# Eleven products of a zero tile on TensorE, and another order of the calls in the queues, in an attention and state-space kernel

### What is the reference?

```python
# layer 0: attention over the tokens of one image
xn = group_norm(x, gamma, beta)                       # 8 groups
q, k, v = split(w_qkv @ xn, 3)
out = v @ softmax(q.T @ k * C ** -0.5).T
x = x + w_proj @ out + b_proj
# layer 1: a state-space block (Mamba 2) over the 256 tokens
u = layernorm(x over channels) * norm_g + norm_b
z, xBC, dt = split(u @ in_w.T)
dt = softplus(dt + dt_bias)
xs, B, C = split(silu(causal_conv_4_taps(xBC) + conv_b))
state_t = state_(t-1) * exp(dt_t * A) + dt_t * x_t * B_t     # 4 heads, 16 x 32 state
y = rms_norm((state_t . C_t + D * xs) * silu(z)) * rms_w
out = y @ out_w.T
gate = sigmoid(se2 @ relu(se1 @ mean_over_tokens(out)))
return x + out * gate
```

### What does the change do?

Eleven products of the zero tile with itself (128 x 128 with 128 x 512, bf16) come to PE's queue: three of hold_attention into bank 2, six of hold_scan into bank 1, two of hold_output into bank 0. Nothing reads what they write. Each stands behind a wait that keeps it from writing a bank still in use. Beside that, calls change places in the queues of PE, ACT, DVE and POOL; what each call issues and waits for stays the same. SP's queue, its transfers and those that ACT issues stay as they are. In the diff a line with a sign is a call taken out or put in, and the others show where it stands.

```diff
 POOL
             masked_decay(1, 2)
+            masked_decay(1, 3)
             rms_rstd(0, 0)
-            masked_decay(1, 3)
             wide_decay(1)
 ACT
             keys_copy(0)
-            late_constants()
             values_copy(0)
...
             probT_copy(0, 0)
+            probT_copy(0, 1)
             softmax(1, 0)
-            probT_copy(0, 1)
+            late_constants()
             probT_copy(1, 0)
...
             layer_affine(0)
-            h_copy(0)
             conv_tanh(0, 0)
             conv_tanh(0, 1)
             dt_exp(0)
+            gate_tanh(0)
             c_copy(0)
-            gate_tanh(0)
             layer_affine(1)
+            h_copy(0)
+            h_copy(1)
             conv_tanh(1, 0)
             dt_exp(1)
-            h_copy(1)
             decays(0, 0)
             decays(0, 1)
             conv_tanh(1, 1)
+            c_copy(1)
             decays(0, 2)
-            gate_tanh(1)
             chunk_state(0)
             decays(0, 3)
-            c_copy(1)
+            gate_tanh(1)
             square(0, 0)
 DVE
             layer_scale(1, 1)
+            dt_magnitude(0)
             conv_silu(0, 0)
-            dt_magnitude(0)
             conv_silu(0, 1)
             softplus(0, 0)
             softplus(0, 1)
+            gate_silu(0)
             softplus(0, 2)
             softplus(0, 3)
             softplus(0, 4)
-            gate_silu(0)
...
             softplus(0, 9)
+            softplus(0, 10)
             dt_argument(1)
-            softplus(0, 10)
             weights()
             dt_magnitude(1)
             token_inputs(0)
-            conv_silu(1, 0)
             softplus(1, 0)
             softplus(1, 1)
             softplus(1, 2)
-            weigh(0, 0)
             softplus(1, 3)
             softplus(1, 4)
             softplus(1, 5)
+            softplus(1, 6)
+            softplus(1, 7)
             state_inputs(0)
+            conv_silu(1, 0)
+            conv_silu(1, 1)
+            weigh(0, 0)
+            softplus(1, 8)
             weigh(0, 1)
             weigh(0, 2)
-            conv_silu(1, 1)
-            softplus(1, 6)
-            softplus(1, 7)
+            softplus(1, 9)
+            softplus(1, 10)
+            weigh(0, 3)
             gated(0, 0)
-            softplus(1, 8)
-            softplus(1, 9)
             carried(0)
             gate_silu(1)
-            softplus(1, 10)
-            weigh(0, 3)
-            token_inputs(1)
+            mask_products(1)
             sum_of_squares(0, 0)
-            mask_products(1)
             gated(0, 1)
             weigh(1, 0)
+            token_inputs(1)
             state_inputs(1)
...
             weigh(1, 2)
+            gated(1, 0)
             weigh(1, 3)
             carried(1)
-            gated(1, 0)
             gated(1, 1)
 PE
+            def hold_clock(where):
+                mm(where[:, :], busy[:, 0:128], busy[:, :], start=True, stop=True)
+            def hold_attention(i):
+                pe.wait_ge(s_prob, K)
+                hold_clock(ps_excited)
+            def hold_scan(i):
+                pe.wait_ge(s_wconv, 1)
+                hold_clock(ps_tapped)
+            def hold_output(i):
+                pe.wait_ge(s_zg, PAIRS)
+                hold_clock(ps_se)
...
             transpose_prob(0, 1)
+            hold_attention(0)
             attend(0, 0)
             transpose_prob(1, 0)
             attend(0, 1)
             conv_weights()
             transpose_prob(1, 1)
+            hold_attention(1)
             attend(1, 0)
-            transpose_h(0)
             attend(1, 1)
             transpose_u(0)
-            weights()
+            hold_scan(0)
+            hold_attention(2)
+            transpose_h(0)
             convolve(0)
             project_dt(0)
+            weights()
+            hold_scan(1)
+            hold_scan(2)
             project_z(0)
+            hold_scan(3)
+            hold_scan(4)
             transpose_u(1)
+            hold_scan(5)
             transpose_h(1)
             products(0)
...
             chunk_output(0, 0)
+            products(1)
             chunk_output(0, 1)
+            carried(0)
             chunk_output(0, 2)
-            carried(0)
-            products(1)
+            segment_sums(1, 0)
+            out_project(0, 0)
+            chunk_output(0, 3)
             transpose_s(1)
-            out_project(0, 0)
-            segment_sums(1, 0)
-            chunk_output(0, 3)
             segment_sums(1, 1)
+            out_project(0, 1)
             segment_sums(1, 2)
-            out_project(0, 1)
             chunk_state(1)
...
             chunk_output(1, 3)
+            hold_output(0)
             out_project(1, 0)
+            hold_output(1)
+            out_project(1, 1)
             squeeze(0)
-            out_project(1, 1)
             transpose_out(0, 0)
             transpose_out(0, 1)
             excite(0)
             squeeze(1)
-            excite(1)
             transpose_out(1, 0)
             transpose_out(1, 1)
+            excite(1)
```

### What does the profiler show before the change?

How to read it: one execution, slowest core, us unless ns; L and a number is a source line. 1 busy time by engine, 2 the same in 40 slices (tenths; PEclk the granted TensorE clock), 3 DMA queues, 4 the chain that set the end, 5 groups by cost and what they waited for, 6 DMA issues and landing times.

```text
span 57.4 us, 1020 instructions
## 1 busy us (share of the span) xinstructions
PE 48.9 (85%) x326; PEld 34.3 (60%) x326; DVE 35.2 (61%) x140; ACT 25.1 (44%) x66; POOL 18.9 (33%) x44
## 2 busy tenths in 40 slices
PE   0999899898999698559999999999999999994500
PEld 0335487758879495268988533668834666783300
DVE  0066813971997983782696079872867858346540
ACT  0621853879735507790000488793014743231300
POOL 5910699800053080000079100000798060044000
PEclk9999999999999999975555999999999999999995
DMA  0690000000000000000000000000000000000022
GB/s 0 186 307 3 0 0 0 0 0 0 0 0 0 11 6 0 0 0 0 0 0 0 0 0 0 0 6 11 0 0 0 0 0 0 0 0 0 0 91 91
DMA packets 868, 1.02 MB, mean 18 GB/s; under 512 B 96, under 2 KB 736, under 8 KB 864
## 3 DMA queue, kind: packets, MB, share of 16 engines
q1 hardware_dynamic: 576, 0.53, 3.1%
q10 hardware_dynamic: 288, 0.45, 2.1%
HBM read 0.71 MB, written 0.26 MB: 17 GB/s over the span
## 4 chain that ended last, share of the span: by engine, by line
PE 73%; DVE 7%; ACT 6%; issue 4%; POOL 4%; POOLq 1%; ACTq 0%
PE bank L1018 13%; PE bank L982 10%; PE bank L914 6%; PE bank L836 6%; PE bank L1003 5%; PE bank L1061 4%; PE bank L886 4%; PE bank L1057 4%; PE bank L995 3%; PE bank L899 3%; PE bank L1040 2%; ACT half_t L412 2%; PE bank L937 2%; PE bank L1030 1%; POOL grs L255 1%
## 5 line engine op out<-in xcount | busy, mean ns | idle before, releaser
L289 POOL TENSOR_SCALAR_AFFINE_SELECT am<-a 128x512 f32<-128x512 f32 x8 | 5.2, 679 | 8.8 <-DVE a L649 8.8
L1018 PE MATMUL bank<-am,after 128*128 128x512 f32 x16 | 7.8, 609 | 0.1
L430 ACT ACTIVATE decay<-bank 128x512 f32<-128x512 f32 x8 | 4.7, 593 | 4.3 <-PE bank L1018 4.2
L982 PE MATMUL bank<-uc,conv_w 64*128 64x256 f32 x32 | 5.6, 505 | 0.5 <-ACT uc L402 0.5
L689 DVE TENSOR_TENSOR att<-decay,gm 128x512 f32<-128x512 f32 x8 | 5.5, 697 | 0.2
L836 PE MATMUL bank<-busy 128*128 128x512 bf16 x12 | 4.5, 534 | 1.4 <-POOL busy L236 1.4
L412 ACT ACTIVATE half_t<-bank,half_bias 128x256 f32<-128x256 f32 x4 | 1.9, 470 | 8.4 <-PE bank L982 8.4
L284 POOL TENSOR_TENSOR lrs<-lve,minus_half 128x2 f32<-128x2 f32 x4 | 2.7, 691 | 7.6 <-DVE lve L585 7.6
L304 POOL TENSOR_TENSOR yrs<-yve,minus_half 128x2 f32<-128x2 f32 x4 | 3.1, 782 | 5.7 <-DVE yve L723 5.7
L982 PEld LDWEIGHTS bank<-uc,conv_w 64*128 64x128 f32 x32 | 4.2, 257 | 1.1 <-issue 0.6
L914 PE MATMUL bank<-vals,probT 128*128 128x65 f32 x32 | 4.1, 271 | 0.3 <-ACT probT L386 0.3
(11 more groups left out here) (140 smaller groups left out, 102.0 us busy)
## 6 DMA issues: line engine op xcount, KB each, us to landing
params_late<-in_late ACTq DMA_DIRECT2D x1, 311.0 KB, 3.7
out<-res SPq DMA_DIRECT2D x2, 128.0 KB, 1.7
params_early<-in_early SPq DMA_DIRECT2D x1, 129.0 KB, 3.2
xc<-in_x ACTq DMA_DIRECT2D x1, 128.0 KB, 2.7
xc<-in_x SPq DMA_DIRECT2D x1, 128.0 KB, 2.5
```

The costliest lines, as they stand in the source:

```text
L289: nc.gpsimd.affine_select(out=am[:, p, k, :, :], in_=a[:, p, k, :].unsqueeze(2).to_broadcast([128, NH, T]), compare_op=ALU.is_ge, fill=0.0 ...
L430: nc.scalar.activation(decay[:, p, k, :, :].rearrange("p h t -> p (h t)"), ps_S[(K * p + k) % len(ps_S)][:, :], ACT.Exp).then_inc(s_decay, 1)
L982: last = mm(ps_conv[b][:, 0:N], conv_w[rows, j, :], uc[rows, p, j:j + N], start=(j == 0), stop=(j == TAPS - 1))
L1018: mm(ps_S[(K * p + k) % len(ps_S)][:, :], after[:, :], am[:, p, k, :, :].rearrange("p h t -> p (h t)"), start=True, stop=True).then_inc(s_ ...
```

### How long did it take before?

| | |
|---|---|
| median of three runs | 60.3 us (59.61 to 60.3) |
| the profiled execution | 59.41 us |
| its span, first to last instruction | 57.4 us |
| what lies around the span | 2.0 us |
| busy share of the span: PE, PE weight loads, DVE, ACT, POOL | 85%, 60%, 61%, 44%, 33% |
| mean granted TensorE clock | 0.926 |
| share of the chain that ended last: PE, DVE, ACT, issue, POOL | 73%, 7%, 6%, 4%, 4% |

### What happened to the run time?

Change in run time: -5.6%.

The changed kernel takes 57.69 us (median of four executions, 56.66 to 58.77) against 60.3 before. The ratio, of the two shorter executions of this kernel (56.66 and 56.75) to the three shorter of the kernel before (59.61 to 60.3, a fourth took 62.08), is 0.944, with a 95% interval of 0.929 to 0.959; that of the medians is 0.957. That is faster, and the median is within the range. The value forecast was 56.9.

A forecast was written before the change was run, and what follows sets the result against it. PE's own rate bounds 25 to 50 us, at half clock for 6.85. Span 57.4 - 3.02 + 0.05 + 0.1 = 54.5, plus 2.0 is 56.5; 57.4 from the median; middle 56.9, range 55.9 to 58.8.

The forecast's parts named there:

- The mechanism: 25.0 to 31.85: filling PE after project_dt keeps the clock at 2.4 GHz and not 1.2; gain 3.02 us.
- the thin stretch: PE's stage from 21.85, after the convolution, up to products(0): busy 1.71 of 3.15 us, just ahead of the half clock.
- the clock falls anyway: Rival, 8%: the filling does not stop the fall, or the slow stretch is only moved; 59.4 to 60.5 us.
- slower: Rival, 4%: clock already down when project_dt ends, products(0) some 2.1 us late; 61.6 by the profiled execution, 62.4 by the median.
- queue stalled: Rival, 10%: att(0, 0), mask products or cs late beyond their covers, or a later, shorter fall; 57.6 to 59 us.
- The rule on idle gaps: Trainium skill blames long idle gaps between bursts; by it the 1.17 us wait would hardly have caused the fall.
- The sum: Path from products(0) to segment_sums(0, 0): 0.97 products, 0.45 transposes, 0.13 project_dt, 1.47 convolution; 3.02 us, start at 29.8.
- The covers: Slack before PE would wait: 0.02 us for cs at products(0), 0.35 for att(0, 0), 0.4 for convolve(1).
- Excite's place: At the end, excite(1) behind transpose_out(1) makes the last step wait for the gate: 0.05 to 0.1 us more.
- The reading of the start: Start: eight zero products 430 ns each, the next four 220 ns apart, so zero products bring the clock up.

The follow-up runs named there:

- the order alone: All eleven zero products taken out of the changed kernel's PE queue, leaving only the new call order; 58.40, 60.73, 61.51 and 61.68 us.

### Why was the prediction right, and where it was not?

- **The mechanism held.** The clock fell behind the thin stretch, the five zero products filled it, and the clock stayed. Taking them out brings the old rows back, and putting them alone into the old order gives the whole gain in executions with the full clock early. The rivals "the clock falls anyway" and "slower" did not come; no queue stalled. The rule on idle gaps, from which I had given the first its chance (the Trainium skill, TensorE: Matmul & The Clock Gate, Why this matters for your kernels), does not fit this kernel: without the five the longest wait in the thin stretch ahead of the fall was 1.18 us, and five short products in the stretch were enough. Nor does that wait alone decide: the profiled execution of the order alone had 1.17 us and kept its clock.
- **The sum was 0.2 us short.** From products(0) to the first segment sum the gain was 3.23 us (7.84 to 4.61), where I had 3.02: products 0.90 for my 0.97, the transposes 0.45 as forecast, project_dt 0.30 for 0.13, the convolution 1.56 for 1.47. I had taken project_dt from an instance at the end of a burst; in the chain it is 0.35. The first segment sum was due at 29.8 and came at 29.75 in the second profile, in part by luck, as products(0) began 0.16 later there than in the kernel before. The two transposes that I counted among the filling stood in the stretch before, too.
- **The covers held.** products(0) started out of a wait for cs, with PE free 0.23 us ahead of it where I had 0.02; weigh(0, 0) ended at 34.00, 0.48 ahead of chunk_output(0, 0), where I had 0.35 of cover. From 29.75 to 47.00 PE was busy throughout, as the stages show.
- **Excite's place was mis-sized**: 0.23 us where I had 0.05 to 0.1. I let excite begin 0.25 behind the transposes' start; it ran behind their end (51.22, 0.41 after 50.81), and ACT's gate followed that by itself.
- **What I got wrong is what the trace of one execution stands for.** I treated the fall as a property of the kernel before. It came in 22 of 28 executions. In those in which it didn't come, the kernel before took 56.22 to 56.49 us with the clock up early, no more than the changed kernel's 56.40 to 56.98. So the change does not make the best execution shorter; it makes the fall rare (none in ten). I saw that the median before lay 0.9 above the profiled execution and split the difference. No trace shows where that 0.9 came from. Five of the 28 executions took 60.0 to 60.3 us; their spans are 58.0 to 58.2 and their mean clocks 0.897 to 0.903, against 57.4 and 0.926 in the profiled one, so they look like a longer time at the low clock and not like a late start. The result's median is 0.8 above my value for another reason: the late rise at the start, worth 1.9 us, came in two of its four executions, and the median lies between the two groups. With the early rise, 56.66 and 56.75 us stand beside my 56.5 for such an execution.
- **That the range held was partly luck.** Its upper end, 58.8, was put there for queue stalls that did not come. It just took in the late executions (up to 58.77), which the prediction did not have.
- **The reading of the start was too simple.** Between the eight zero products and the next four stand the first small products, too (4.81 to 5.47 in the kernel before), so the earlier trace rows does not show that zero products alone bring the clock up. That they hold it in the thin stretch is what the experiments show.
- What is left open: why the same thin stretch lets the clock fall in one execution and not in another, and what makes the rise at the start early or late. No kernel here could set either.

### What carries over to other kernels?

Read the granted clock stage by stage: if it falls behind a stretch in which TensorE stands waiting, and the stage after it is bound by TensorE, try products that nobody reads inside that wait: here they cost nothing and the full rate stayed. Put them only there, since elsewhere they did nothing that shows here, and on the last path they cost up to 0.3 us. Before a trace's clock is taken for the kernel's, look at the mean clock of several executions; and when a small product is moved in the queue, follow who waits for the gate at its end.

### What did the runs show of the hardware that was not expected?

**The rise at the start is early or late for the same program.** The first eight zero products come some 420 ns apart, at the low level, in all traces. The four behind the first small products differ. In the second profile of the changed kernel they came 220 ns apart (5.54 to 6.42, the first two rows); in the result's profile 422 ns (6.26 to 7.95), and the transposes behind them were slow as well (1.06 us for four, against 0.60):

```profile
5.54 1.04 PE L836 MATMUL bank<-busy 128*128 128x512 bf16 x4
6.42 0.60 PE L860 MATMUL bank<-ident,xc 128*128 128x128 f32 x4
```

```profile
1.38 3.59 PE L836 MATMUL bank<-busy 128*128 128x512 bf16 x8 [1.38 <-POOL busy L236]
5.14 0.57 PE L845 MATMUL bank<-gin,group_mean 128*128 128x6 f32 x2 [0.17 <-DVE gin L530]
...
6.26 1.89 PE L836 MATMUL bank<-busy 128*128 128x512 bf16 x4
7.95 1.06 PE L860 MATMUL bank<-ident,xc 128*128 128x128 f32 x4
```

The convolution then started at 21.86 and not at 19.99. The clock row reads full clock there, so only the distance between products tells. In these traces a later landing of x does not go with a late rise: with excite put back the group means (L845) came at 5.09 and the rise was early, and with the products in the old order they came at 4.78 and it was late. Here are those two, in this order:

```profile
5.09 0.54 PE L845 MATMUL bank<-gin,group_mean 128*128 128x6 f32 x2
...
5.93 1.04 PE L836 MATMUL bank<-busy 128*128 128x512 bf16 x4
```

```profile
4.78 0.56 PE L845 MATMUL bank<-gin,group_mean 128*128 128x6 f32 x2
...
5.90 1.89 PE L836 MATMUL bank<-busy 128*128 128x512 bf16 x4
```

**Two fillings of the stretch did the same.** Zero products and transposes of the identity held the full clock alike, in 10 of 10 and 6 of 6 executions; no other filling was tried.
